# ALiBi attention of a macaron block: heads in pairs, and P*V matmuls of four heads issued in turn to the four quarters of the output partitions

**Profiler page.** How to read it: one execution, slowest core, us unless ns; L and a number is a source line. 1 busy time by engine, 2 the same in 40 slices (tenths; PEclk the granted TensorE clock), 3 DMA queues, 4 the chain that set the end, 5 groups by cost and what they waited for, 6 DMA issues and landing times. The chain is left out here.

```text
span 1026.0 us, 29029 instructions; the slowest of 8 cores (1011.6 to 1026.0 us)
## 1 busy us (share of the span) xinstructions
PE 940.3 (92%) x9821; PEld 737.7 (72%) x9821; DVE 866.1 (84%) x3357; ACT 825.5 (80%) x2557; POOL 624.8 (61%) x742
## 2 busy tenths in 40 slices
PE   2799999999999999997689994699999999999995
PEld 1578788787887887886457673477777777877874
DVE  5999999999999999995455445589999999999972
ACT  2689999999999999997364442489999899899982
POOL 4687777777777777763200003667777787786650
PEclk9999999999999999999689996699999999999995
DMA  7421332232233233211000004423413424311210
GB/s 193 112 73 43 89 98 53 79 97 69 62 97 84 55 89 84 54 43 33 16 1 1 1 1 116 119 53 93 103 48 76 120 53 108 88 53 28 63 30 6
DMA packets 52684, 68.86 MB, mean 67 GB/s; under 512 B 16829, under 2 KB 37178, under 8 KB 52538
## 3 DMA queue, kind: packets, MB, share of 16 engines
q1 hardware_dynamic: 52538, 67.01, 25.5%
HBM read 35.34 MB, written 0.20 MB: 35 GB/s over the span
## 5 line engine op out<-in xcount | busy, mean ns | idle before, releaser
L639 ACT ACTIVATE f_pr<-f_pr,f_mn 128x96 f32<-128x96 f32 x672 | 243.0, 366 | 1.6 <-DVE f_mn L744 0.3
L550 POOL TENSOR_TENSOR f_qk<-f_qk,f_swap 128x512 f32<-128x512 f32 x168 | 220.8, 1320 | 29.2 <-DVE f_swap L711 28.6
L560 POOL TENSOR_TENSOR f_pr<-f_pr,f_rden 128x384 f32<-128x384 f32 x168 | 138.9, 827 | 105.0 <-DVE f_rden L755 104.8
L744 DVE CUSTOM_DVE_ANT_0 f_pr<-f_psS,mask,f_norms 128x96 f32<-128x96 f32 x672 | 177.0, 308 | 12.3 <-PE f_psS L844 11.1
L824 PE MATMUL f_psQ<-w_high,f_xs_high 128*128 128x512 f32 x252 | 127.1, 504 | 27.9 <-DVE f_swap L711 13.7
L844 PE MATMUL f_psS<-f_kT,f_qT 64*64 64x96 f32 x2688 | 141.6, 256 | 2.2 <-DVE f_mn L744 1.8
L639 ACT ACTIVATION_READ_ACCUMULATOR f_pr<-f_pr,f_mn 128x1 f32 x672 | 128.7, 192 | 0.0
L844 PEld LDWEIGHTS f_psS<-f_kT,f_qT 64*64 64x64 f32 x2688 | 94.0, 132 | 47.3 <-issue 23.5
L711 DVE TENSOR_TENSOR f_swap<-f_psQ,f_tabs 128x256 f32<-128x256 f32 x336 | 124.3, 409 | 0.0
L865 PEld LDWEIGHTS f_psO<-f_prT,f_v_half 96*64 96x64 f32 x2688 | 91.5, 139 | 39.5 <-issue 28.1
L865 PE MATMUL f_psO<-f_prT,f_v_half 96*64 96x64 f32 x2688 | 111.4, 229 | 7.5 <-DMA f_v_half<-f_v 6.6
(11 more groups left out here) (132 smaller groups left out, 1929.6 us busy)
## 6 DMA issues: line engine op xcount, KB each, us to landing
f_v_half<-f_v SPq DMA_DIRECT2D x42, 384.0 KB, 4.8
f_v_half<-f_v SPq DMA_DIRECT2D x42, 256.0 KB, 3.8
f_wstage<-in_L_ffn_Wqkv SPq DMA_DIRECT2D x24, 384.0 KB, 5.8
f_wstage<-in_L_ffn_Wqkv SPq DMA_DIRECT2D x15, 512.0 KB, 6.7
f_wo<-in_L_ffn_Wo SPq DMA_DIRECT2D x12, 512.0 KB, 6.8
f_w<-in_L_ffn_W SPq DMA_DIRECT2D x12, 341.0 KB
f_v_half<-f_v SPq DMA_DIRECT2D x30, 128.0 KB, 2.8
f_qk<-in_L_ffn_Wqkv SPq DMA_DIRECT2D x6, 256.0 KB, 8.8
```

The lines of the kernel that those rows point to most:

```text
L550: nc.gpsimd.tensor_tensor(chunk, chunk, swap[:, k % 2, :], ALU.add).then_inc(rot_ready, 1)
L560: nc.gpsimd.tensor_tensor(group, group, rden[:, 4 * k:4 * k + 4].unsqueeze(2).broadcast_to([P, 4, KEYS]), ALU.mult).then_inc(p_ready, 1)
L639: last = nc.scalar.activation(pr[:, hd, :], pr[:, hd, :], ACT.Exp, scale=-1.0, bias=mn[:, hd:hd + 1], accum_out=row_sum[:, hd:hd + 1])
L744: last = nc.vector.tensor_tensor_reduce(pr[:, hd, :], S[k % 2][:, hh * KEYS:(hh + 1) * KEYS], const["mask"][:, int(t == 0), :], norms[:, t ...
```

**Old kernel.**

- time, median of 3 runs (lowest to highest): 1026.72 us (1024.52 to 1027.77)
- profiled execution, slowest core (core 0): span: 1026.0 us
- spans of all cores: 1011.6 to 1026.0 us
- busy share of the span: PE, DVE, ACT, POOL: 92%, 84%, 80%, 61%
- 500 to 520 us: PE, DVE, ACT busy; granted clock: 13.80, 11.76, 11.15 us of 20; 0.76
- 520 to 540 us: 20.00, 10.04, 10.80 us of 20; 0.90
- 540 to 560 us: 20.00, 10.01, 10.11 us of 20; 1.00
- 560 to 580 us: 20.00, 10.09, 9.11 us of 20; 1.00
- 580 to 600 us: 20.00, 10.29, 9.93 us of 20; 1.00
- 540 to 600 us: weight loads for P*V (L1197): 232, 23.0 us busy, mean 109 ns
- 540 to 600 us: readouts of the row minimum (L1116): 29, mean 83 ns

**Task.**

```python
x = x + 0.5 * ffn(layernorm(x))        # six layers of local attention and a gated MLP ("macaron")
# ALiBi attention: x (4, 512, 128) float32, 16 heads of 8 columns
q, k, v = split((layernorm(x) @ W_qkv + b_qkv))            # each (B, 16, 512, 8)
bias = slopes[:, None, None] * minimum(idx[None, :] - idx[:, None], 0)
w = softmax(einsum('bhtd,bhsd->bhts', q, k) / sqrt(8) + bias)
y = einsum('bhts,bhsd->bhtd', w, v)
x = x + (y.transpose(0, 2, 1, 3).reshape(B, T, 128) @ W_proj + b_proj)
x = x + 0.5 * ffn(layernorm(x))        # the macaron again, same weights
```

**Patch.** The 48 units go in pairs: a step of every engine's loop now covers two units. The program of VectorE changes as that of ScalarE does (both row minima, then the copy of the even unit). The transposes lag by two pair steps. The P*V matmuls run in every second step, for the four heads of a group at once, and the inner order is turned: for each key block one matmul of each of the four heads, which write to the four quarters (32 partitions each) of the output. Buffers for the probabilities and their transposes grow from six slots to eight, those for the biased scores shrink from six to four. The last two of the four groups of projections run at pair steps 1 and 3 instead of unit steps 1 and 5, and the work at the end of a query tile runs at pair steps 11 to 14 after the tile's first.

```diff
-    SL = 6
-    PROJECT_AT = {1: 2, 5: 3}
-    LAG_T, LAG_PV, LAG_OT, LAG_OB, LAG_ON, LAG_WP = 4, 6, 6, 8, 9, 11
+    PAIRS_ALL, QUADS = units // 2, units // 4
+    SL_S, SL = 4, 8
+    PROJECT_AT = {1: 2, 3: 3}
+    LAG_T, LAG_PV = 2, 4
+    LAG_OT, LAG_ON, LAG_ONT, LAG_WP = 11, 12, 13, 14
+    STEPS = H2 // 2 * (WT - 1) + LAG_WP + 1
...
+        def tail(j, lag):
+
+            qt, rest = divmod(j - lag, H2 // 2)
+            return qt if rest == 0 and 0 <= qt < WT else None
...
@@ scalar
+                if j < PAIRS_ALL:
+                    for k in (2 * j, 2 * j + 1):
+                        act.wait_ge(sc_ready, k + 1)
+                        need(act, pT_ps, k - SL + 1)
+                        nc.scalar.activation(pr[:, k % SL, :], sc[:, k % SL_S, :], ACT.Exp, bias=nm[:, k:k + 1],
+                                             scale=-1.0).then_inc(exp_ready, 1)
+                if 0 <= j - LAG_T < PAIRS_ALL:
+                    u = 2 * (j - LAG_T) + 1
                     act.wait_ge(pT_ps, u + 1)
-                    need(act, pv_ps, u - SL + 1)
+                    need(act, pv_ps, (u - SL) // 4 + 1)
...
@@ tensor
-            for k in range(units + LAG_WP + 2):
...
+            for j in range(STEPS):
+                if j in PROJECT_AT:
+                    project(PROJECT_AT[j])
+                if j < PAIRS_ALL:
+                    for k in (2 * j, 2 * j + 1):
+                        qt, hd = k // H2, k % H2
+                        c, r = hd // 4, 32 * (hd % 4)
+                        need(pe, sc_ready, k - 1)
+                        if qt == 0 and hd % 4 == 0:
+                            pe.wait_ge(qk_ready, 2 * c + 2)
+                        nc.tensor.matmul(S[k % 2][:, :], qkT[r:r + 32, 1, c, P * qt:P * (qt + 1)],
+                                         qkT[r:r + 32, 0, c, :], start=True, stop=True).then_inc(s_ps, 1)
+                if 0 <= j - LAG_T < PAIRS_ALL:
+                    for u in (2 * (j - LAG_T), 2 * (j - LAG_T) + 1):
+                        pe.wait_ge(exp_ready, u + 1)
+                        wait_copied(pe, u - 2)
+                        for a in range(TPS):
+                            last = nc.tensor.transpose(T[u % 2][:, P * a:P * (a + 1)],
+                                                       pr[:, u % SL, P * a:P * (a + 1)], ident)
+                        last.then_inc(pT_ps, 1)
-                u = k - LAG_PV
-                if 0 <= u < units:
-                    qt, hd = u // H2, u % H2
-                    wait_copied(pe, u)
-                    c, j = hd // 4, 32 * (hd % 4)
-                    if hd == 0:
+                p, rest = divmod(j - LAG_PV, 2)
+                if rest == 0 and 0 <= p < QUADS:
+                    qt, c = divmod(p, H2 // 4)
+                    wait_copied(pe, 4 * p + 2)
+                    wait_copied(pe, 4 * p + 3)
+                    if c == 0:
                         need(pe, oT_ready, qt - 1)
                     for a in range(TPS):
-                        last = nc.tensor.matmul(A[qt % 2][j:j + 32, P * c:P * (c + 1)], v[:, a, hd, :],
-                                                prT[:, u % SL, P * a:P * (a + 1)],
-                                                start=(a == 0), stop=(a == TPS - 1), skip_group_check=True)
+                        for n in range(4):
+                            u = 4 * p + n
+                            last = nc.tensor.matmul(A[qt % 2][32 * n:32 * n + 32, P * c:P * (c + 1)], v[:, a, 4 * c + n, :],
+                                                    prT[:, u % SL, P * a:P * (a + 1)],
+                                                    start=(a == 0), stop=(a == TPS - 1), skip_group_check=True)
                     last.then_inc(pv_ps, 1)
```

More of the change, by code:

```diff
@@ L978, in alibi_phase @@
         v = sb("v", [P, TPS, H2, 32])
-        sc = sb("sc", [P, SL, NT])
+        sc = sb("sc", [P, SL_S, NT])
         nm = sb("nm", [P, units])
@@ L1047, in _ @@
                     project(c)
-            for k in range(units + LAG_WP + 2):
[L1049 to L1057, removed]
+            for j in range(STEPS):
[9 more added lines that the diff above has]
+                    u = 2 * (j - LAG_T) + 1
                     act.wait_ge(pT_ps, u + 1)
-                    need(act, pv_ps, u - SL + 1)
+                    need(act, pv_ps, (u - SL) // 4 + 1)
                     nc.scalar.activation(prT[:, u % SL, :], T[u % 2][:, :], ACT.Copy).then_inc(pT_ready["ACT"], 1)
-                if k >= H2 + LAG_OT and (k - LAG_OT) % H2 == 0:
-                    qt = (k - LAG_OT) // H2 - 1
-                    act.wait_ge(pv_ps, H2 * (qt + 1))
+                qt = tail(j, LAG_OT)
+                if qt is not None:
+                    act.wait_ge(pv_ps, H2 // 4 * (qt + 1))
                     need(act, oN_ps, qt)
                     nc.scalar.activation(oT[:], A[qt % 2][:, :], ACT.Copy).then_inc(oT_ready, 1)
-                if k >= H2 + LAG_ON + 1 and (k - LAG_ON - 1) % H2 == 0:
-                    qt = (k - LAG_ON - 1) // H2 - 1
+                qt = tail(j, LAG_ONT)
+                if qt is not None:
                     act.wait_ge(onT_ps, qt + 1)
@@ L1106, in _ @@
             dve.wait_ge(dist_loaded, 16)
[L1107 to L1120, removed]
+            for j in range(STEPS):
+                if j in PROJECT_AT:
+                    project(PROJECT_AT[j])
+                if j < PAIRS_ALL:
+                    for k in (2 * j, 2 * j + 1):
+                        qt, hd = k // H2, k % H2
+                        dve.wait_ge(s_ps, k + 1)
+                        need(dve, exp_ready, k - SL_S + 1)
+                        off = (WT - 1 - qt) * P
+                        nc.vector.tensor_tensor_reduce(sc[:, k % SL_S, :], S[k % 2][:, :], dist[:, off:off + NT],
+                                                       -slopes[hd], HUGE, ALU.add, ALU.min, nm[:, k:k + 1]
+                                                       ).then_inc(sc_ready, 1)
+                if 0 <= j - LAG_T < PAIRS_ALL:
+                    u = 2 * (j - LAG_T)
                     dve.wait_ge(pT_ps, u + 1)
-                    need(dve, pv_ps, u - SL + 1)
+                    need(dve, pv_ps, (u - SL) // 4 + 1)
                     nc.vector.tensor_copy(prT[:, u % SL, :], T[u % 2][:, :]).then_inc(pT_ready["DVE"], 1)
-                if k >= H2 + LAG_OB and (k - LAG_OB) % H2 == 0:
-                    qt = (k - LAG_OB) // H2 - 1
+                qt = tail(j, LAG_ON)
+                if qt is not None:
                     ov = M[:, :].rearrange("p (h x) -> p h x", x=32)
@@ L1132, in _ @@
                                             ALU.mult).then_inc(on_ready, 1)
-                if k >= H2 + LAG_WP + 1 and (k - LAG_WP - 1) % H2 == 0:
-                    qt = (k - LAG_WP - 1) // H2 - 1
+                qt = tail(j, LAG_WP)
+                if qt is not None:
                     dve.wait_ge(y_ps, qt + 1)
@@ L1207, in _ @@
                     last.then_inc(oN_ps, 1)
-                if k >= H2 + LAG_ON and (k - LAG_ON) % H2 == 0:
-                    qt = (k - LAG_ON) // H2 - 1
+                qt = tail(j, LAG_ONT)
+                if qt is not None:
                     pe.wait_ge(on_ready, qt + 1)
                     nc.tensor.transpose(M[:, 0:P], on[:].rearrange("p h d -> p (h d)"), ident).then_inc(onT_ps, 1)
-                if k >= H2 + LAG_WP and (k - LAG_WP) % H2 == 0:
-                    qt = (k - LAG_WP) // H2 - 1
+                qt = tail(j, LAG_WP)
+                if qt is not None:
                     pe.wait_ge(onT_ready, qt + 1)
```

**Estimate beforehand.** The prediction took TensorE to bound the ALiBi stage: four heads fall from 8.0 to 5.6 us, twelve groups save 28 us, less 3 us for the edges. So 1026.7 - 25 = about 1001 us, range 989 to 1015.

**After the run.** Faster: a run takes 3.1% less time than it did.

| | before | changed |
|---|---|---|
| time, median (lowest to highest) | 1025.73 us (1024.52 to 1027.77) | 995.73 us (993.99 to 1040.73) |
| ratio, 95% interval | | 0.9686 [0.9648, 0.9724] |
| profiled execution: span of the slowest core | 1026.0 us (core 0) | 994.1 us (core 2) |
| spans, median of eight cores | 1018.7 us | 987.5 us |
| first macaron stage, median | 496.6 us | 497.4 us |

A forecast was written before the change was run, and what follows sets the result against it.

The forecast's parts named there:

- TensorE bounds the ALiBi stage before, and nothing else changes: Steady ALiBi stage: TensorE busy 20.00 of every 20 us, VectorE and ScalarE near half; macaron stages don't change.
- P*V in turn to the four quarters: ALiBi P*V: 124 ns an instruction falls to an estimated 50, between 31 and 62; four heads 1.6 us instead of 3.97.
- The score and transpose work stays: ALiBi stage on TensorE: each head keeps its score matmul of 0.42 us and four transposes of 0.59 us.
- TensorE stays the limit and the lags hide the exchange: ALiBi, four heads: TensorE 5.6 us, VectorE 4.5, ScalarE less; lags of two and four pair steps hide the exchange.
- Three microseconds taken off for the edges of the stage: ALiBi stage edges: 3 us off the gain for lower clock behind projections and last four P*V waiting for the last copy.
- The way to the other side: ALiBi P*V: no overlap, bare weight loads of 99 ns, four heads 3.2 us more, kernel 1065 us; slower given 0.07.

**Why the prediction was right, and which term was mis-sized.**

The forecast was faster, 1001 us with a range of 989 to 1015. The measured time is 995.7 us against 1025.7 us: 30 us less where 25 were forecast. That the two lie so close is partly luck, since errors of opposite sign met: for twelve rounds of four heads, P*V gave back 7 us more than forecast (1.01 instead of 1.6 us a round), scores and transposes 14 us that were not forecast, and new waits took 11 us that were not forecast either.

**TensorE bounds the ALiBi stage before, and nothing else changes: held.** All of the gain lies in that stage, 124.4 to 90.8 us on the median core, and the macaron stages kept their times. With only the order turned back, all P*V instructions of one quarter before those of the next, P*V of four heads took 1.38 us more and the round of four heads 1.37 us more, so what the order saves in P*V is saved in full.

**P*V in turn to the four quarters runs "more than twofold but not fourfold", 50 ns an instruction, 1.6 us for four heads, since the two passes of an fp32 matmul follow each other in one quarter: this is the term that was mis-sized.** It measured 32 ns and 1.01 us, a 3.9th of the 3.96 us before. The reason given was wrong: the passes of one quarter do not hold back the others. With two whole matmuls (four instructions) in a row for each quarter P*V took 1.05 us, nearly as little as in the changed kernel. Only longer runs cost: six in a row 1.73 us, eight in a row 2.39 us. In single starts, a quarter alone starts an instruction each 109 ns, the next quarter of the program begins when the fifth of a run of eight starts, and with six in a row when the third does. That is what four places for each quarter give, one running and three behind (or two whole matmuls; the runs cannot tell these apart). A row of the kernel before showed it already: at the end of the ALiBi stage 24 P*V instructions of three quarters follow each other, eight in a row for each, and the last starts 1.72 us after the first, where one quarter after the other would need 3 x 0.788 = 2.4 us. The forecast took its price from P*V of the macaron stage, 34 ns for 64 columns in two halves. That row could not tell the case, since two halves at full overlap give the same as two passes that block: 2 instructions for each 58 ns.

The Trainium skill, "TensorEngine Tiling (Array Packing)", section "Theoretical Speedup", gives up to 4 times for a dimension of at most 32; the trace agrees, 3.96 to 1.01 us. The Trainium skill, "TensorE: Matmul & The Clock Gate", section "Part 3: Packing small matmuls — row/col tiling", says that matmuls start and end strictly in program order. The runs differ from it: with eight instructions in a row for a quarter, starts come in pairs 6 to 30 ns apart from the fifth on, while one quarter alone never starts two within 109 ns, so some start ahead of earlier ones of the other quarter. The measurement decides here.

**"The score and transpose work stays": missed.** Two neighbouring score matmuls contract over different 32 partitions, and start 4 ns apart: 0.42 us for both instead of 0.84. With the scores in pairs and P*V left as it was, the kernel took 1016.2 us, ratio 0.9908 [0.9881, 0.9936], the stage 115.9 us. With the four quarters kept and the scores of a pair set apart it took 1007.0 us, the stage 101.7 us, part of it a lower clock on some cores (the stage took 100.6 us on the best core, 111.7 on the worst). The eight transposes of a pair, in a row, take 1.02 us and not 2 x 0.59.

**"TensorE stays the limit and the lags hide the exchange" between the engines: half right.** VectorE was not the limit, and needed even less than the 4.5 us forecast: it was busy for 77% of a round of 4.80 us, 3.7 us. The 4.5 us were added up from mean durations, and neighbours overlap in the records. TensorE's own work for four heads is 2 x 0.43 + 2 x 1.02 + 1.01 = 3.91 us, but a round takes 4.80. The other 0.89 us is waiting: the second pair of scores stretches over 1.15 us instead of 0.43, since each needs one of two buffers that VectorE has yet to reduce, and the transposes behind it wait for the exponential, 1.19 us instead of 1.02. The waits are read from the trace; no run with more buffers tested them. So the sum for four heads is 8.0 - 2.95 (P*V) - 0.84 (scores) - 0.32 (transposes) + 0.89 (new waits) = 4.8 us, where the forecast had 5.6. TensorE's work fell by 4.1 us, and the new waits took back 0.89 of them.

**Three microseconds taken off for the edges of the stage: too little.** Twelve rounds of 3.2 us are 38.4 us, and the stage gained 33.6. From the first score to the first P*V the median core took 18.4 us instead of 13.8, since the first P*V now waits for four heads (with P*V one head at a time and only the scores in pairs it was 13.7). The clock rose later as well: between 520 and 540 us the granted clock of the cores was 0.74 to 0.86 instead of 0.87 to 0.95. What that cost by itself was not separated.

**The way to the other side, that the quarters don't overlap and each weight load lies bare, 3.2 us more for four heads: did not happen.** The loads of four quarters lie beside each other like the matmuls: four start within 20 ns, each 106 to 110 ns long.

The main cause of the measured outcome is that P*V matmuls of four heads, which write to different quarters of the output partitions, run at the same time: P*V of four heads fell from 3.96 to 1.01 us, 2.95 us of the 4.1 us by which TensorE's work for four heads fell. Of these, 1.57 us come with the four heads' P*V in a row in the old inner order (2.39 us, where they overlap in part), and 1.38 us with the turned order; with the old inner order the kernel took 1009.3 us. An estimated 0.35 us of the 1.57 need no overlap: within a head starts lie 109 ns apart after a first distance of 133, but 203 ns pass from its last start to the next group, and three of four such ends and first distances fall away (3 x 0.094 + 3 x 0.024). The pair of scores comes second with 0.84 us.

**What to carry to other kernels.**

Matmuls with 32 output partitions took a quarter of the time here once those of different quarters stood near each other in the program. So ask of every such product in the kernel, on the contraction side as well (scores over 32 partitions), who its neighbour is. The order need not be perfect: runs of four instructions for one quarter cost almost nothing here (1.05 us instead of 1.01), runs of six and eight did cost (1.73 and 2.39 us). After such a gain look for the buffer that the other engines free: here 0.89 us of 4.80 were waits that go back to the two score buffers; whether a third would return it was not tried.

**What the runs showed of the hardware.**

- An fp32 matmul of 128 columns with 32 output partitions starts its instructions 109 ns apart within one quarter of the outputs (the first distance is 133 or 134 ns). Instructions of four quarters start 6 to 7 ns apart and run beside each other, also when they write to the same 128 columns of one PSUM buffer.
- The starts fit a rule by which a quarter holds four instructions (or two whole fp32 matmuls) before it stops the program behind it. For 32 P*V instructions the last start came 0.81, 0.85, 1.27, 1.53 and 2.19 us after the first for the changed order, runs of four, two quarters at a time, runs of six, and runs of eight. The records don't name the quarter; it is inferred from the order of the program.
- Two fp32r score matmuls of 32 partitions and 512 columns, on different contraction partitions and different PSUM buffers, took 0.42 us together, as one did.
- With the two scores of each pair set apart, one core's granted clock fell to the lower level (0.53 in the mean of 570 to 580 us) right after 10 us in which TensorE had been busy for 9.64 us at 1.00. At the lower level four heads took 8.93 us instead of 5.57. Another core of the same execution kept 1.00 from 540 to 580 us. What set the clock was not looked into.
